# A DiT-style layer on one core: the coming step's h computed by VectorE in the MLP slot

## What was changed

In the iterations with both c and m, h is computed by VectorE alone, right after the statistics and their aggregation in slot 6: eight operations (x - mean) * (1 + ca) into u, then eight operations u * rstd + sa into h, one per tile. ScalarE's normalisation in slots 8 and 9 and GpSimd's four operations in slots 10 to 13 are gone. GpSimd's addition of the output bias to the step p's h (hb), which reads the h that is about to be overwritten, moves ahead of the gating in slot 6, and after it comes the inverse deviation of x, which was in slot 7. The first iteration (no c) keeps the old way.

```diff
@@ ScalarE, iteration
-                    if m is not None and n == 8 and c is not None:
-                        m_norm(m, 0)
-                    if m is not None and n == 9 and c is not None:
-                        m_norm(m, 1)
@@ GpSimd
             def p_hb(s, p, q):
+                pool.wait_ge(h_ready, 2 * p + 2)
...
+                    if p is not None and n == MLP_SLOT and c is not None:
+                        p_hb(s, p, 0)
+                        p_hb(s, p, 1)
+                    if m is not None and n == MLP_SLOT and c is not None:
+                        inv_std("x", m)
                     if s is not None and n == MLP_SLOT:
...
                         a_gate_x1(s, 1)
                         a_mix(s, 1)
-                    if p is not None and n == MLP_SLOT:
+                    if c is None and n == MLP_SLOT:
                         p_hb(s, p, 0)
                         p_hb(s, p, 1)
-                    if m is not None and n == 7 and c is not None:
-                        inv_std("x", m)
...
-                    if m is not None and n == 10 and c is not None:
-                        m_scale(m, 0)
-                    if m is not None and n == 11 and c is not None:
-                        m_shift(m, 0)
-                    if m is not None and n == 12 and c is not None:
-                        m_scale(m, 1)
-                    if m is not None and n == 13 and c is not None:
-                        m_shift(m, 1)
@@ VectorE
+            def m_h(m):
+
+                dve.wait_ge(rstd_done["x"], m + 1)
+                for q in range(2):
+                    for t in range(TILES):
+                        k = q * TILES + t
+                        last = dve.scalar_tensor_tensor(out=u[:, q, t, :], in0=xa[:, q, t, :], scalar=mv["x"][:, k, 0:1],
+                                                        in1=modr[:, ROW_CA, seq(m, q), :], op0=ALU.subtract, op1=ALU.mult)
+                    last.then_inc(u_ready, 1)
+                dve.wait_ge(hb_ready, 2 * m)
+                for q in range(2):
+                    dve.wait_ge(u_ready, 2 * m + q + 1)
+                    for t in range(TILES):
+                        k = q * TILES + t
+                        last = dve.scalar_tensor_tensor(out=h[:, q, t, :], in0=u[:, q, t, :], scalar=rstd["x"][:, k:k + 1],
+                                                        in1=modr[:, ROW_SA, seq(m, q), :], op0=ALU.mult, op1=ALU.add)
+                    last.then_inc(h_ready, 1)
@@ VectorE, slot 6
                             for i in range(2 * FC):
                                 m_stats(m, i)
+                            if c is not None:
+                                aggregate("x", m)
+                                m_h(m)
...
-                    if m is not None and n == MLP_SLOT:
+                    if m is not None and n == MLP_SLOT and c is None:
                         aggregate("x", m)
```

## What the kernel has to compute

```python
h = _layernorm(x, axis=-1) * (1 + ca) + sa          # the change acts here
x = x + ga * _L0_attn_ref(h, ...)                   # causal linear attention + GELU MLP
h = _layernorm(x, axis=-1) * (1 + cb) + sb
x = x + gb * _L0_ffn_ref(h, ...)                    # 16 experts, top 4 of 2 groups, shared expert
...
def _layernorm(x, axis=-1, eps=1e-05):
    m = jnp.mean(x, axis=axis, keepdims=True)
    v = jnp.var(x, axis=axis, keepdims=True)
    return (x - m) / jnp.sqrt(v + eps)
```

## Where the time went without the edit

| what | value |
|---|---|
| median of three runs | 742.25 us (741.72 to 744.31) |
| profiled execution: its own time, span of the trace | 741.58 us, 739.7 us |
| TensorE, VectorE, ScalarE, GpSimd busy | 87%, 70%, 54%, 52% of the span |
| TensorE busy in the expert slots after the MLP slot, 404.8 to 410.9 us | 6.10 of 6.10 us |
| the same, 410.9 to 427.0 us (clock 0.89) | 13.53 of 16.10 us |
| the same, 427.0 to 445.0 us | 15.66 of 18.00 us |
| VectorE busy, 391.2 to 404.8 us (MLP slot) | 1.66 of 13.60 us |
| VectorE busy, 427.0 to 445.0 us | 16.71 of 18.00 us |
| GpSimd, mean and inverse deviation of x in slot 7 | 408.99 to 411.31 us |

### One profiled run, no edit

The page is one execution under the profiler, slowest core; times in us unless marked ns, Lnnn a source line. Parts: engine busy times, 40 slices in busy tenths (PEclk is TensorE's granted clock), DMA queues, the critical chain, the costliest instruction groups (busy, mean ns, idle before and its releaser), DMA issues.

```text
span 739.7 us, 9331 instructions
## 1 busy us (share of the span) xinstructions
PE 641.7 (87%) x2952; PEld 451.7 (61%) x2952; DVE 521.5 (70%) x1537; ACT 396.2 (54%) x696; POOL 382.6 (52%) x373
## 2 busy tenths in 40 slices
PE   4778169997999889997999889997999999899996
PEld 2555056665676666665675666665675766566674
DVE  5667965659882898649883898649982897368553
ACT  3336234674547735674547736675457643564453
POOL 3433813466544764466554764467554543545554
PEclk9659657999999999999999999999999999999999
DMA  7020110000120003000020003000020002000100
GB/s 243 6 58 1 45 41 1 0 1 15 44 58 1 0 15 101 1 0 15 22 79 0 2 14 101 0 1 15 4 70 0 1 16 72 0 2 14 43 7 23
DMA packets 29649, 20.92 MB, mean 28 GB/s; under 512 B 2144, under 2 KB 27680, under 8 KB 29600
## 3 DMA queue, kind: packets, MB, share of 16 engines
q1 hardware_dynamic: 29600, 20.33, 8.8%
HBM read 11.93 MB, written 4.19 MB: 22 GB/s over the span
## 4 chain that ended last, share of the span: by engine, by line
PE 52%; DVE 24%; ACT 12%; POOL 6%; issue 4%; DMA 0%; SPq 0%; POOLq 0%; DVEq 0%; ACTq 0%
PE psR L419 7%; DVE un L926 4%; PE psA L291 4%; PE psR L392 3%; POOL hid_l L843 3%; PE psB L291 3%; PE psA L293 3%; PE psA L292 3%; PE psB L293 3%; PE psB L292 3%; DVE hid L1112 3%; PE psY L291 3%; PE psC L477 3%; ACT u L607 2%; PE psY L293 2%
## 5 line engine op out<-in xcount | busy, mean ns | idle before, releaser
L843 POOL TENSOR_TENSOR hid_l<-hid,hid_h 128x512 fp32r<-128x512 f32 x144 | 186.6, 1296 | 256.0 <-ACT hid_h L701 255.4
L1103 DVE TENSOR_TENSOR gu<-psB,g 128x512 f32<-128x512 f32 x128 | 87.8, 686 | 132.9 <-ACT g L694 119.5
L694 ACT ACTIVATE g<-psA 128x512 f32<-128x512 f32 x128 | 75.7, 591 | 100.5 <-PE psA L293 99.9
L701 ACT ACTIVATE hid_h<-hid 128x512 fp32r<-128x512 f32 x144 | 90.2, 626 | 67.9 <-DVE hid L1112 61.2
L1112 DVE TENSOR_TENSOR hid<-psC,gu 128x512 f32<-128x512 f32 x128 | 87.8, 686 | 8.1 <-PE psC L477 5.7
L291 PE MATMUL psY<-hid_h,w_h 128*128 128x512 f32 x144 | 63.3, 439 | 8.8 <-POOL hid_l L843 8.4
L477 PE MATMUL psC<-combT,sel 128*128 128x512 f32 x128 | 58.5, 457 | 12.2 <-DVE hid L1112 10.8
L419 PE MATMUL psR<-gf,f 128*128 128x512 f32 x128 | 63.8, 592 | 0.0
L291 PE MATMUL psA<-h_h,w_h 128*128 128x512 f32 x128 | 62.4, 488 | 0.5
L292 PE MATMUL psY<-hid_h,w_l 128*128 128x512 f32 x144 | 57.3, 398 | 0.0
L293 PE MATMUL psY<-hid_l,w_h 128*128 128x512 f32 x144 | 57.2, 397 | 0.0
(11 more groups left out here) (227 smaller groups left out, 1483.2 us busy)
## 6 DMA issues: line engine op xcount, KB each, us to landing
xa<-in_x SPq DMA_DIRECT2D x16, 256.0 KB, 3.3
xb<-in_x SPq DMA_DIRECT2D x16, 256.0 KB, 4.2
Xo<-X SPq DMA_DIRECT2D x8, 512.0 KB, 3.2
out<-o SPq DMA_DIRECT2D x16, 256.0 KB, 2.3
X<-in_w1T SPq DMA_DIRECT2D x1, 512.0 KB, 5.1
Xo<-in_w3T SPq DMA_DIRECT2D x1, 512.0 KB, 5.9
gu<-in_w2T SPq DMA_DIRECT2D x1, 512.0 KB, 6.2
y<-in_sel SPq DMA_DIRECT2D x1, 512.0 KB, 6.0
```

Of the source, the lines that this page charges most:

```text
L694: act.activation(g[:, n % 2, :], psA[:, :], ACT.Silu).then_inc(silu_done, 1)
L701: act.activation(hid_h[rows, n % 3, :], hid[rows, n % 3, :], ACT.Copy).then_inc(hid_hi, 1)
L843: pool.tensor_tensor(hid_l[:, n % 3, :], hid[:, n % 3, :], hid_h[:, n % 3, :].bitcast(F32), ALU.subtract).then_inc(hid_lo, 1)
L1103: dve.tensor_tensor(gu[:, n % 2, :], psB[:, :], g[:, n % 2, :], ALU.mult).then_inc(gu_ready, 1)
```

## On the chip

The edit saved 0.63% of the run time.

The changed kernel takes 737.32 us (median of six runs, 736.97 to 740.07), the kernel before 742.73 us (six runs, 741.72 to 744.31). The ratio is 0.9937 with a 95% interval of 0.9922 to 0.9951: 5.4 us, 0.6%, faster. The profiled execution of the changed kernel is its slowest, 740.07 us, so the two traces stand only 1.5 us apart; what the traces are good for here is the stretches inside an iteration.

What follows compares the result with a forecast made beforehand. TensorE was taken as busiest, but waiting after the MLP slot on a chain through ScalarE and VectorE. Per iteration 1.3 - 2.2 = -0.9 us, 4.5 us over five iterations, gave 738 us, range 730 to 747.

Steps and rivals of the forecast that it cites:

- The gain of 2.2 us per iteration: Behind the MLP slot: removing ScalarE's two normalisations of x (3.3 us) and GpSimd operations returns 2.2 of TensorE's 4.9 us idle.
- The gain by VectorE being held up less by GpSimd, up to slot 13: Four small operations (3.16 us) and slots up to 13: removing four 1.27 us GpSimd operations frees VectorE; no separate size.
- VectorE starts its new work near 400.4 us and ends near 408 us: MLP slot: sixteen operations, 4.8 us, start after GpSimd's inverse deviation, slowed by gating; end 3.2 us after unit 6's product was due.
- Of VectorE's lateness some 1.3 us reach TensorE: MLP slot: TensorE has other work until about 407 us, so only some 1.3 us of the delay reaches it.
- The net, -0.9 us per iteration: Each of five iterations: 1.3 us lost minus 2.2 us won, 4.5 us faster in all, giving 738 us.
- The rival, a slowdown in the MLP slot that takes 3 us against 2 won, 747 us: MLP slot: worse shared slowdown, VectorE ends at 410 us, 5 us slower in all; any slower end had chance 0.22.

## Review

### Why the prediction was right, and where its terms were not

The forecast was 738 us in a range of 730 to 747; 737.32 us was measured. The direction and the shape of the sum (a gain after the MLP slot, a smaller loss in it) were right. Both terms were about 2 us per iteration too small, and the reason given first for the gain was not the main one. That the total came within 1 us is luck: the two errors cancelled.

**The main cause.** Some VectorE operations are held up while GpSimd's run beside them, and the change moves that collision from a stretch where VectorE is nearly full to one where it was idle. With only GpSimd's four scale and shift operations (1.27 us each, in five iterations) cut to 4 of 128 columns, the kernel before became 16.5 us faster, 725.94 us. With only ScalarE's normalisations of x cut it became 5.5 us faster, 736.95 us. With both relieved and only a quarter of VectorE's new work the changed kernel took 719.23 us, 23.2 us less than before. Of these, about 18 us are given back in the MLP slot, because the first eight of VectorE's new operations fall beside GpSimd's gating and take 6.45 us instead of 2.2; with the gating cut to 4 of 128 columns and all sixteen operations in, the kernel took 719.44 us. What is left is 5.4 us. Not every VectorE operation is held up: the products of the expert units, which have one input from PSUM, take 0.65 to 0.69 us in every one of their 256 instances in the kernel before.

- **The gain of 2.2 us per iteration, put down first to ScalarE's two normalisations on the chain of waits (3.3 us).** This is the term that was mis-sized, and its first reason carried little of it. After the MLP slot the traces show 4.1 to 4.6 us won per iteration, and ScalarE's part is 5.5 us in five iterations, 1.1 us each. The normalisations did stand on the chain of waits, but with them gone the next thing on it was VectorE, busy in 20.12 of 20.67 us and still held by GpSimd: the four normalising operations of the residual X kept their 3.06 us, and operations that make q and k, behind their elu activation, kept 1.67 us. An entry of the chain is worth only what separates it from the next limit.
- **The gain by VectorE being held up less by GpSimd, up to slot 13.** The forecast named it second and gave it no size of its own within the 2.2 us. It is 16.5 us in five iterations, 3.3 us each, and the larger part. Four GpSimd operations of 1.27 us, 5.1 us in all, cost the iteration about two thirds of their own length: when they were shortened, the four operations on the residual X fell from 3.16 to 2.20 us, and two of the operations that make q and k ran in 0.69 us.
- **VectorE starts its new work near 400.4 us and ends near 408 us.** By the clock of the kernel before it started at about 400.2 and ended at 408.8 us (398.71 and 407.25 us in the changed kernel, whose same GELU comes 1.52 us earlier). The start was right. The collision was worse than allowed: it added 4.2 us (8.54 us for sixteen operations that take 4.37 us with the gating cut), where the forecast had 2.8 us (7.6 us for 4.8). That the operations by themselves are cheaper than the 0.3 us assumed, 0.27 us each, hid a part of this.
- **Of VectorE's lateness some 1.3 us reach TensorE.** Too small: the product of unit 6 came 3.9 us late, and TensorE waited 2.41 us for it. The forecast's own times, 408 us for VectorE and 407 us for TensorE, give 1.0 us; the trace adds 0.8 us by which VectorE ended later and the 0.7 us that the product itself takes before TensorE can go on, together close to the 2.41 us. The stretch grew by 3.0 us where the clock stayed full, and by 4.1 to 4.3 us in the four iterations of the profiled run where the granted clock fell to 0.92 in that stretch.
- **The net, -0.9 us per iteration.** In the iteration of the changed kernel whose clock stayed full it is 3.0 - 4.5 = -1.5 us against the same iteration before (18.27 and 36.1 us before, 21.30 and 31.6 us after). About 0.4 us of this is the clock that fell in that iteration before; against one before at full clock (18.29 and 35.6 us) it is -1.0 us. In the four others it is close to nothing, -0.3 to +0.1 us. The median gain of 5.4 us is 1.1 us per iteration, near the full-clock figure. That the six runs differ (736.97 to 740.07 us) by how many of their iterations lose the clock fits these rows, and the slowest run has the lowest mean granted clock, 0.939 against 0.944 to 0.949, but only that run was profiled, so it isn't shown.
- **The rival, a slowdown in the MLP slot that takes 3 us against 2 won, 747 us.** The loss was as large as it said, 3.0 to 4.3 us. It did not win because the gain was also twice what was forecast.

On the collision the Trainium skill, page "SBUF — State Buffer", section "Who interferes with whom", says that a VectorE instruction with two SBUF inputs contends with a GpSimd instruction that reads SBUF, since its second input comes through an interface that the two share. The traces agree: the first of the new operations, with two SBUF inputs, has a median of 862 ns beside the gating and 347 ns without it, while GpSimd's gating operations grow from 1.28 to 1.40 us at most. The four normalising operations of the residual X have only one tensor input, so this rule does not account for them; that they fall from 3.16 to 2.20 us is shown by the run with GpSimd's scale and shift cut.

### What to carry to other kernels

Before an operation is moved between engines, look for what runs on GpSimd and VectorE at the same time: the moved work costs what it collides with, here 6.45 us for eight operations that take 2.2 us alone, and removing GpSimd work can give time back by way of VectorE, here 3.3 us per iteration for 5.1 us of GpSimd's work. An idle stretch of an engine counts only for the part in which the new work can start and its neighbour is quiet; here VectorE idled 6.7 us of the slot waiting for GpSimd and then ran beside it. And a wait on the chain is not a saving: check what stands right behind it, by taking out each half of a change alone.

### What the runs showed that was not expected

- With GpSimd's scale and shift shortened and ScalarE's normalisations taken out one at a time, the savings add up almost exactly: 16.5 + 5.5 = 22.0 us, against 23.2 us with both gone. The two stretches after the shared expert's silu then take 12.92 and 18.61 us, the same lengths as in the kernel before in the iteration that follows these five and makes no h at all.
- The granted clock fell at different places. Before, it was 1.00 in the third iteration and 0.90 in the fourth, in the stretch up to the gate's tanh; there TensorE waited 2.26 us for the normalisation of the residual X, and behind the wait its matmuls were spaced 0.43 us apart instead of 0.23 us (the lower of the two levels, 1.2 and 2.4 GHz). After the change that stretch keeps 1.00 in both, and the stretch with the wait of 2.40 to 2.41 us for unit 6 shows 0.92 in four of the five iterations; in the other one, the fourth, the same wait of 2.41 us brings no fall, and the stretch is 1.1 to 1.3 us shorter.
